# Mamba scan: in two of eight groups, one unit of z·C is added to the next group's unit by a DMA that GpSimd issues

**Profile.** One profiled execution on the slowest core, in us unless ns is written; L12 is line 12 of the kernel. 1 busy time (PEld: TensorE's weight loads), 2 busy tenths in 40 slices (PEclk: granted clock), 3 DMA queues, 4 the chain that ended last, 5 costly groups with the idle time before them and its releaser, 6 DMA issues.

```text
span 3608.1 us, 119462 instructions
## 1 busy us (share of the span) xinstructions
PE 3386.7 (94%) x51938; PEld 1549.7 (43%) x51938; DVE 3122.9 (87%) x3007; ACT 2536.4 (70%) x3847; POOL 1740.1 (48%) x1559
## 2 busy tenths in 40 slices
PE   7999999999999999997899999999999999999997
PEld 4556555555555555554323323233232332332322
DVE  6898888889898888986897997989979989799896
ACT  4666657676666757664398695985958959679598
POOL 5798888879788888975210312203112131121210
PEclk8999999999999999999999999999999999999999
DMA  4544545444544545542702506106052070330700
GB/s 126 140 121 118 142 110 149 124 137 126 141 133 115 147 115 137 138 131 83 119 14 34 85 2 92 28 19 100 2 78 41 3 109 10 60 59 2 106 2 13
DMA packets 145230, 307.74 MB, mean 85 GB/s; under 512 B 24484, under 2 KB 64068, under 8 KB 144452
## 3 DMA queue, kind: packets, MB, share of 16 engines
q1 hardware_dynamic: 144708, 300.10, 36.3%
HBM read 230.68 MB, written 35.13 MB: 74 GB/s over the span
## 4 chain that ended last, share of the span: by engine, by line
PE 18%; ACT 12%; issue 11%; DVE 10%; DMA 1%; SPq 0%; ACTq 0%; DVEq 0%; POOL 0%
ACT probs L1544 12%; PE ps L1331 6%; PE ps L1316 4%; DVE neg_max L1658 2%; PE ps L1433 2%; PE ps L1366 2%; PE ps L1346 1%; PE ps L1378 1%; PE ps L1277 1%; DVE acc L1815 1%; DVE att L1717 1%; DVE acc L1803 1%; DVE x1T L1640 1%; DVE acc L1748 1%; DVE x1T L1638 1%
## 5 line engine op out<-in xcount | busy, mean ns | idle before, releaser
L353 POOL TENSOR_TENSOR z<-z,c_rep 128x1024 f32<-128x1024 f32 x512 | 1369.5, 2686 | 279.5 <-DVE z L878 270.7
L1544 ACT ACTIVATE probs<-ps,e_scale 128x512 f32<-128x512 f32 x2048 | 1242.4, 702 | 116.4 <-PE ps L1316 114.1
L878 DVE TENSOR_TENSOR_SCAN z<-dA,ps 128x1024 f32<-128x1024 f32 x512 | 1158.8, 2279 | 164.8 <-PE ps L411 114.9
L1658 DVE TENSOR_REDUCE neg_max<-ps 128x1 f32<-128x1024 f32 x1024 | 1187.8, 1217 | 43.9 <-PE ps L1277 42.3
L725 ACT ACTIVATE dA<-rep,a_rep 128x1024 f32<-128x1024 f32 x512 | 566.3, 1142 | 227.6 <-DVE z L878 217.3
L411 PEld LDWEIGHTS ps<-diag,u_t 64*64 64x64 f32 x32768 | 530.6, 136 | 382.7 <-issue 382.4
L1316 PE MATMUL ps<-q_st,k_st 50*128 50x512 f16 x2048 | 632.4, 384 | 35.4 <-ACT probs L1544 28.6
L411 PE MATMUL ps<-diag,u_t 64*64 64x64 f32 x32768 | 596.8, 222 | 54.8 <-DVE z L878 35.8
L1331 PE MATMUL ps<-probs,v_h 128*32 128x256 f32 x8192 | 647.7, 390 | 0.6 <-ACT o_sb L1551 0.6
L1277 PE MATMUL ps<-k_st,q_st 48*128 48x512 f16 x2048 | 600.1, 384 | 7.1 <-DVE neg_max L1658 6.2
L433 PE MATMUL ps<-z,eye 128*64 128x512 f32 x2048 | 503.7, 611 | 21.8 <-ACT ps L653 19.9
(11 more groups left out here) (184 smaller groups left out, 2808.3 us busy)
## 6 DMA issues: line engine op xcount, KB each, us to landing
c_rep<-c_scratch SPq DMA_DIRECT2D x512, 256.0 KB, 4.0
rep<-delta SPq DMA_DIRECT2D x128, 256.0 KB, 5.5
q_st<-qk_halves SPq DMA_DIRECT2D x192, 128.0 KB, 9.9
k_st<-qk_halves SPq DMA_DIRECT2D x192, 128.0 KB, 10.6
qk_halves<-qk_parts SPq DMA_DIRECT2D x32, 512.0 KB, 10.8
x_nat<-in_x SPq DMA_DIRECT2D x9, 1024.0 KB, 7.8
x_rows<-x_nat SPq DMA_DIRECT2D x9, 1024.0 KB, 7.4
xT<-in_xT SPq DMA_DIRECT2D x8, 1024.0 KB, 7.9
```

The lines of the kernel that those rows point to most:

```text
L353: pool.tensor_tensor(z[:, k % ZR, :], z[:, k % ZR, :], c_rep[:, slot, :], ALU.mult).then_inc(s_zc, 1)
L878: dve.tensor_tensor_scan(z[:, k % ZR, :], dA[:, k % AR, :], pair(1 + k % 2), 0.0, ALU.mult, ALU.add).then_inc(s_z, 1)
L1544: act.activation(probs[:, kt, half * HALF:(half + 1) * HALF], ps[:, ring_bank(("probs", h, 2 * kt + half)), :], ACT.Exp, scale=e_scale[:, ...
L1658: dve.tensor_reduce(neg_max[:, h % 2, qt:qt + 1], pair(qt % 2), AX.X, ALU.max, negate=True).then_inc(s_mx, 1)
```

**Old kernel.**

- time, median of 3 runs: 3613.94 us (3609.24 to 3613.96)
- the profiled execution's own time / its span: 3609.97 us / 3608.1 us
- busy over the span: PE 3386.7, DVE 3122.9, ACT 2536.4, POOL 1740.1 us
- busy in 800 to 1600 us (251 units): PE 768.20, DVE 710.52, ACT 525.73, POOL 680.22 us
- DMA in 800 to 1600 us: 0.47 of 16 engines, 129 GB/s, granted clock 1.00
- GpSimd's product L353, x512: 1369.5 us busy, 2686 ns each
- VectorE's scan L878, x512: 1158.8 us busy, 2279 ns each

**Task.**

```python
dA  = exp(einsum('bld,dn->bldn', delta, A))
dBx = einsum('bld,bln->bldn', delta * x, Bm)
z_t = dA_t * z_{t-1} + dBx_t            # per channel d and state n
y_t = einsum('bdn,bn->bd', z_t, c_t)    # sum over the 16 states
y   = (y + x * D) * silu(res)
```

**Patch.** For groups 1 and 4 of each block of 128 channels, after GpSimd has multiplied unit 0 of the next group (2 and 5), it waits for that product and issues a DMA that adds the 512 KB tile of unit 0 of group 1 (or 4) to the tile of unit 0 of group 2 (or 5) in SBUF. `add` of groups 1 and 4 then has the matmuls of unit 1 only, and `add` of groups 2 and 5 waits for the DMA. Before VectorE scans into the buffers of a joined group again, it waits for the DMA as well. There are 2 joins in a block of channels, 64 in the run.

```diff
+        JOINED = (1, 4)
+        JOINS = len(JOINED)
+
+        def joins(block, n):
+            return 16 * (block * JOINS + n + 1)
...
+            def join(i, n):
+
+                to, of = (i - 0) % ZR, (i - 2) % ZR
+                pool.wait_ge(s_zc, i + (1 + CZ))
+                if n:
+                    pool.wait_ge(s_acc, n * 16)
+                pool.dma_start(z[:, to:to + 1, :], z[:, of:of + 1, :], accum_op=ALU.add).then_inc(s_acc, 16)
...
                     pool.tensor_tensor(z[:, k % ZR, :], z[:, k % ZR, :], c_rep[:, slot, :], ALU.mult).then_inc(s_zc, 1)
+                    m, g, j = k // 16, k // QN % NG, k % QN
+                    if g - 1 in JOINED and j == 0:
+                        join(i, (b * M + m) * JOINS + JOINED.index(g - 1))
...
                 pe.wait_ge(s_zc, b * U + (grp * QN + QN + CZ))
+                if g - 1 in JOINED:
+                    pe.wait_ge(s_acc, joins(b * M + m, JOINED.index(g - 1)))
                 for half in range(2):
-                    for j in range(QN):
+                    for j in range(1 if g in JOINED else 0, QN):
...
+                    back = b * GR + k // QN - ZR // QN
+                    if k % QN == 0 and back >= 0 and back % NG in JOINED:
+                        dve.wait_ge(s_acc, joins(back // NG, JOINED.index(back % NG)))
```

More of the change, by code:

```diff
@@ L191, in mamba_phase @@
         s_seed = sem("sums_seeded")
+        s_acc = sem("z_joined")
         s_yg = sem("y_gated")
```

**After the run.** The edit cost 1.3% of the run time.

The kernel got slower: 3660.43 us (median of 4 runs, 3654.07 to 3661.64) against 3613.95 us before (3609.24 to 3614.19). The ratio is 1.0128, with a 95% interval of 1.0112 to 1.0145. The profiled execution has a span of 3652.3 us (3608.1 before). The last scan ends at 1724.5 us of the span instead of 1677.5 us, 47 us later, and the whole span is 44 us longer, so the loss is made in the Mamba phase.

What follows compares the result with a forecast made beforehand. TensorE was taken to set the pace where the change acts, with VectorE the next limit in places. 3614 us less 45 us gained plus 8 us of waits gave 3577 us, 8 times in 10 between 3545 and 3650 us.

Steps and rivals of the forecast that it cites:

- 45 us from TensorE: Gain kept from 62 us of TensorE's time, since VectorE, 89% busy, becomes the next limit in places and bursts swallow some.
- 8 us for late landings: Charge where GpSimd runs behind without a gap: the add comes sooner after the product and TensorE waits, 8 us in all.
- TensorE is the tightest engine of the Mamba phase: Between 800 and 1600 us TensorE sets the pace: busy 768.20 of 800 us, VectorE 710.52, GpSimd 680.22.
- Half an add is worth 0.97 us, 62 us in all: An add's matmuls run one behind another in 1.94 us; dropping two of four in 64 adds saves TensorE 62 us.
- The transfer lands unseen: 512 KB adding transfer lands in an estimated 6 to 8 us, within 10.5 us before its add; most joins hidden.
- The issue fits into GpSimd's idle time: Issue on GpSimd, estimated at 1 to 2 us, fits twice into its 7.6 us of idle per 16 units.
- VectorE's new wait costs nothing: VectorE's wait for the transfer comes over three units later and costs nothing.
- The way to the other side: Landing after 12 us or issue of 3 us and more makes TensorE wait, about 3680 us; slower by over 0.2%: 0.28.

**Why the prediction was wrong.**

I forecast 3577 us, a gain of 37 us (45 us from TensorE, less 8 us for late landings); the kernel takes 3660.43 us against 3613.95 us, a loss of 46 us.

- **TensorE is the tightest engine of the Mamba phase.** Right as a reading of busy time (96% of 800 us), but it says nothing of what a given matmul costs.
- **Half an add is worth 0.97 us, 62 us in all: wrong, and the first step that failed.** I divided the 1.94 us of an add by two. The two units of a group go to different column halves of the array (partitions 0 to 63 and 64 to 127 of PSUM) and run side by side, so leaving out one unit leaves its partner with the time to itself: 1.93 us for two source matmuls against 1.94 us for four. With these matmuls alone left out of the kernel before, the ratio was 0.9989 (0.9977 to 1.0001), and the adds kept TensorE busy for 508.3 us, against 503.7 us with all of them. This agrees with the Trainium skill, TensorEngine Tiling (Array Packing), section Tiling Modes, by which different tiles can load and multiply in parallel. By this reading a saving would have needed both units of a group to go; no run tried it. The mean of one matmul instruction (608 ns) times their count (1008) is 613 us against 246.2 us busy; this ratio of 2.5 said already that they overlap, and it stood in the rows that I used. Part of such a ratio is only one matmul starting before the last has ended. For matmuls that use all 128 columns of the array it is 256 x 618 = 158 us against 127.0 us, or 1.25, in the kernel before, and the adds have twice that:

```profile
L367 PE MATMUL ps<-xT,w_res 128*128 128x512 f32 x256 | 127.0, 618 | 0.0
```

- **The transfer lands unseen: right.** 5.5 us median against an estimate of 6 to 8 us, and room of about 10 us. The trace shows no wait of TensorE for it, so the 8 us that I charged for stretches where GpSimd is behind were not needed as such. A plain copy of the same tiles issued by SyncE, with the same waits, gave 1.0016 (1.0004 to 1.0029), about 6 us.
- **The issue fits into GpSimd's idle time: right in size (0.88 us and 0.3 us of waiting), wrong in effect, and this is the step that made the kernel slower.** I counted GpSimd's time only against its own slack. The main cause of the loss is that behind an issue of its own GpSimd runs its products of z and C back to back and keeps an instruction of VectorE with two SBUF inputs, which comes while one of them runs, out until it stops. A pass of the convolution of 1.28 us became 4.84 us. This happens in up to three places of each sequence, behind three of its eight joins (a join is one adding transfer), 21 times and 69.2 us of VectorE's time in all, and the kernel lost 46 us. The numbers that show it: the five joins behind which no instruction was held cost nothing when they are kept alone (0.9993, 0.9982 to 1.0005), the other three alone cost 27 us (1.0074, 1.0056 to 1.0093). A copy of 8 KB issued from GpSimd in place of the 512 KB addition costs nearly all of it, 41 us (1.0104, 1.0085 to 1.0122). Memsets that make GpSimd as late without a transfer cost nothing (1.0008, 0.9997 to 1.0018). The kernel after with GpSimd brought to rest once behind each issue loses 10 us instead of 46 (1.0028, 1.0014 to 1.0043).
- **VectorE's new wait costs nothing: right.** No wait for the transfer shows ahead of its scans.
- **The way to the other side** was a landing of 12 us or an issue of 3 us. Neither came: the kernel got slower by a third way, which none of the terms held. Its 3680 us also answer to a wait of 2 us before each of the 64 adds less the 62 us saved; 2 us beyond the saving would be 3742 us.

How far the mechanism is shown: a two-input instruction of VectorE and a product of GpSimd hold each other up in the traces of this case. Before, the pass of 1.26 us that began at 184.94 us pushed GpSimd's product from 2.36 us to about 3.3 us. By the Trainium skill, SBUF — State Buffer, sections SBUF: two separate sides and Who interferes with whom, the two engines share a pair of ports under an exclusive lock that the first keeps for its whole instruction, and a VectorE instruction with two SBUF inputs needs it against a GpSimd instruction that reads SBUF. With memsets in place of the transfer, the trace agrees: a wait of 1.2 us, to the end of one product. Behind an issue it differs: VectorE waited through the end of one product and all of the next (4.84 us in place of 1.28 us), and the measurement decides.

What lets GpSimd keep the lock from one product to the next is argued, not shown. The next product starts before the issue is over (190.85 us against 190.24 + 0.88 = 191.12 us), so parts of GpSimd may run the products out of step and leave no common moment in which the lock is free. That one moment of rest removes most of the loss fits this. The kernel with the 8 KB copy does not: there the next product starts 0.02 us after the issue is over (192.61 us against 192.02 + 0.57 = 192.59 us), and the pass still took 4.52 us. So that early start is not needed to keep VectorE out. By the Trainium skill, DMA: Bandwidth & Descriptors, section SWDGE vs HWDGE vs iDMA, two of GpSimd's cores compute the descriptors of the transfers that it issues; no run here shows the cores one by one.

Open: with the three joins alone the kernel kept 27 of the 46 us by the medians, although VectorE was held as long (69.5 us against 69.2 us), and the other five cost nothing alone. Part of the 19 us is variation between runs: the two kernels' medians, 3646.9 and 3660.43 us, lie 14 us apart and the kernel before measured beside them 6 us (3619.67 and 3613.95 us), and the executions in which the 69.5 and 69.2 us were read took 3653.39 and 3654.07 us. What is left is not assigned, and neither are the 10 us that stay with the moment of rest.

**What to carry to other kernels.**

Before pricing matmuls by rows, compare the busy time of the group with its mean times its count, and the ratio with that of matmuls that use the whole array (1.25 here): where it is far higher (2.5 here), they run side by side, and taking out one of a pair saves nothing. In this kernel a DMA issued from GpSimd cost more than its issue when products followed it without a gap and an instruction of VectorE with two SBUF inputs came while one of them ran. The held ones came two or three units behind the issue; look for such instructions there. Letting GpSimd come to rest once behind the issue took most of the loss away, and a plain copy issued from SyncE held nothing; moving the transfer to another unit was not tried. None of this makes the change pay, as the adds save nothing. When an engine's busy time grows with the same instruction count, list the longest instances by line before looking for waits.

**What was not expected of the hardware.**

- Behind a GpSimd issue of 0.57 us for 8 KB VectorE is held much as behind one of 0.88 us for 512 KB with an addition: 4.52 us and 4.84 us for the same pass of 1.28 us.
- When VectorE's instruction with two SBUF inputs begins first, ahead of GpSimd's first product behind the issue, it is not held: 2.27 us, and GpSimd's products wait instead.
- A rest of GpSimd behind the issue, 8 columns written and waited for, makes it later by 0.5 us and the kernel faster by about 1% (1.0028 against 1.0128, each against the kernel before).
- Holding VectorE for one product costs little: with memsets of 1.05 us its two-input instructions gained 17 us over the run (60.6 + 50.6 + 26.6 us against 52.9 + 41.3 + 26.4 us), and the time did not move measurably.
- An adding transfer of 512 KB within SBUF, issued by GpSimd, landed in 5.5 us, no slower than 256 KB of the delta rows (5.7 us).
